# Softmax attention of a fused kernel: GpSimd, ScalarE and the first scores in another order, and each group's scores from the last block of queries to the first

## The chip, the cores and the metric

The kernel runs on one core of a Trainium2 chip. The metric is device time in microseconds. A core has TensorE (PE in the rows; PEld is its weight load), VectorE (DVE), ScalarE (ACT), GpSimd (POOL) and SyncE (SP), which here only issues transfers. Each engine takes its own instructions in order; between engines, semaphores set the order.

## The reference, cut to what matters

```python
x = x + linear_attention(layernorm(x))
x = x + experts(layernorm(x))
x = x + softmax_attention(layernorm(x))    # the stage that is changed
x = x + experts(layernorm(x))

# softmax_attention, T = 512 tokens, C = 256, 32 heads of 8, 4 batches
q, k, v = (split_heads(h @ W.T + b) for W, b in ((Wq, bq), (Wk, bk), (Wv, bv)))
q, k = rope(q), rope(k)                    # two rotations by tables
scores = q @ k.T / sqrt(8)                 # causal mask
out = softmax(scores) @ v
return out @ Wo.T + bo
```

## The kernel before

x (4 batches of 512 tokens, 16 tiles `n` of 128 tokens) stays in SBUF. The stage has three parts.

**Projections.** For each tile `n`, PE makes q and k in one PSUM bank (`qkv`, banks `p_ps[n % 3]`) and v in half of another (`s_ps`). DVE multiplies q and k by the rope tables (`rope(n)`, into `t1` and `t2`, two deep) and POOL adds the two products into `qkr`. Between them stand the transposes of the next batch (`transpose_x`, read by ACT in `read_x`), DVE's `ln_normalise` of a later batch, ACT's `read_v`, and POOL's addition of the output bias to x.

**Groups.** 4 heads of one batch make a group `G`; there are 32. q and k of a group are split in a high and a low part (`split`, on POOL; group 0 on DVE), transposed by PE (`stack`: s = 0 for q, s = 1 for k, through the one bank `t_ps`), and read out by ACT (`read_q`) and DVE (`read_k`); SP then spreads both over rows (`place_q`, `place_k`). A score (`score`, line 1899) is one matmul for a head and a block of 128 queries against all keys up to it, so 128, 256, 384 or 512 columns; `UNITS` is the order of the 16 scores of a group, block 0 first. DVE takes the maximum of each row (`maxima`, line 2163). With three banks `s_ps`, score `u` waits for maximum `u - 3`. When all 16 are there, DVE writes them into the stacked q (lines 2173 and 2175), PE transposes q once more (`neg`, line 1912), ACT reads it (`read_neg`, line 2272), and a second pass (`keys`, line 1930, and the mask, line 1932) gives scores minus maximum with keys in rows. ACT exponentiates them, and PE multiplies by v (`weigh`, line 1943), whose copy with a column of ones is POOL's (`place_v`). `out_tokens` transposes the result back, and DVE divides (`normalise`).

**Slots.** `slot(G)` on PE, ACT and DVE is written out as 16 steps: the scores and `neg` of group G + 1, the stacks of G + 2, the keys of G and the end of G - 1. `STACK_AT` puts the stacks of q and k at steps 3 and 11, `NEG_AT` puts `neg` at 14. The 16 scores go to steps 0 to 11. Slots 3 to 28 are a loop of two slots a turn; POOL has a loop of its own, `split(G)` and then `place_v(G)`. `split(G)` waits until `neg(G - 2)` is done, and `place_v(G)` until group G - 2 is weighed.

After the last slot come the output projection and the second expert stage.

Of the kernel before, what the change touches and what calls it, by code (L numbers as in the profile page):

```python
# [21 lines left out]
P = 128  # L22
# [1630 lines left out]
def softmax_attention(nc, c):  # L1653
# [11 lines left out]
    UNITS = [(t, h) for t in range(BT) for h in range(HG)]  # L1665
# [8 lines left out]
    STACK_AT, READ_Q_AT, READ_K_AT = [3, 11], 4, 14  # L1674
    LAST_AT, OUT_AT, NORMALISE_AT = 1, 7, 10
    SCORE_STEPS, NEG_AT = 12, 14
    STACK_FIRST = [4, 11]
    with ExitStack() as ctx:
# [37 lines left out]
        t1, t2 = (spare[:, j * 4 * D:(j + 1) * 4 * D].rearrange("p (r s d) -> p r s d", r=2, s=2) for j in range(2))  # L1716
# [43 lines left out]
        def k_bank(G):  # L1760

            return p_ps[1] if at(G, 0) or at(G, 1) else t_ps

        def x_banks(b):

            return (p_ps[2], s_ps[2]) if b == NB else (o_ps, t_ps)
# [65 lines left out]
        def _(pe):  # L1832
            def transpose_x(b):

                pe.wait_ge(normalised, b + 1)
                if b > 0:
                    pe.wait_ge(xT_done, b)
                if b == NB:
                    pe.wait_ge(added, NT - BT)
                for k in range(KD):  # L1840
                    for i in range(BT):
                        last = nc.tensor.transpose(x_banks(b)[k][:, i * P:(i + 1) * P], c.xn[:, i, k * P:(k + 1) * P],
                                                   c.ident[:, :])
                last.then_inc(xT_ps, 1)

            def qkv(b, i):

                n = b * BT + i
                if i == 0:
                    pe.wait_ge(xT_done, b + 1)  # L1850
                if n == 0:
                    pe.wait_ge(w_loaded, 16)
                    pe.wait_ge(bias_set, 1)
                if n >= NPB:
                    pe.wait_ge(rope_a, n - NPB + 1)
                x = xT[b % 2]
                for k in range(KD):
                    nc.tensor.matmul(p_ps[n % NPB][:, :], x[:, k, i * P:(i + 1) * P], w[:, k, 0:2 * D],
                                     start=(k == 0), stop=False)
                nc.tensor.matmul(p_ps[n % NPB][:, :], ones[:, :], bias_rows[:, 0:2 * D], start=False, stop=True)\  # L1860
                    .then_inc(qk_ps, 1)
                if n >= 2 * NSB and n % 2 == 0:
                    pe.wait_ge(v_read, n // 2 - NSB + 1)
                bank = s_ps[n // 2 % NSB][:, (n % 2) * D:(n % 2 + 1) * D]
                for k in range(KD):
                    nc.tensor.matmul(bank, x[:, k, i * P:(i + 1) * P], w[:, k, 2 * D:3 * D],
                                     start=(k == 0), stop=False)
                nc.tensor.matmul(bank, ones[:, :], bias_rows[:, 2 * D:3 * D], start=False, stop=True).then_inc(v_ps, 1)

            def stack(G, par, s):  # L1870

                bank = k_bank(G) if s == 1 else t_ps
                if s == 0:
                    pe.wait_ge(stacked, G + 1)
                if at(G, 0) or at(G, 1):
                    if at(G, 1):
                        pe.wait_ge((q_stacked, k_stacked)[s], G)
                elif s == 0:
                    pe.wait_ge(neg_done, G - 1)
                elif not at(G, 2):  # L1880
                    pe.wait_ge(normed, G - 2)
                else:
                    pe.wait_ge(q_stacked, G + 1)
                for i in range(BT):
                    last = nc.tensor.matmul(bank[:, i * P:(i + 1) * P].bitcast(F32R),
# [16 lines left out]
            def neg(G, par):  # L1902

                pe.wait_ge(halved, G + 1)
                if at(G, 0):
                    pe.wait_ge(q_stacked, G + 2)
                elif at(G, NG - 1):
# [106 lines left out]
            transpose_x(0)  # L2014
            for n in range(NT):
                qkv(n // BT, n % BT)
                if n % BT == 1 and n // BT + 1 < NB:
                    transpose_x(n // BT + 1)
            pe.wait_ge(xT_done, NB)
            pe.wait_ge(rope_a, NT)  # L2020
            pe.wait_ge(v_read, NT // 2)
            pe.wait_ge(consts, 4)
            stack(0, 0, 0)
            stack(0, 0, 1)
            for u in range(NU):
                score(0, 0, u)
                if u in STACK_FIRST:
                    stack(1, 1, STACK_FIRST.index(u))
            neg(0, 0)
            pe.wait_ge(k_stacked, 2)  # L2030
# [4 lines left out]
            for n in range(NT - BT, NT):  # L2035
# [3 lines left out]
                if n == NT - BT:  # L2039
                    transpose_x(NB)  # L2040

        @block.gpsimd
        def _(pool):
# [30 lines left out]
            pool.wait_ge(out_loaded, 32)  # L2074
            for n in range(NT):
# [4 lines left out]
                nc.gpsimd.tensor_tensor(dst, t1[:, n % 2, :, :], t2[:, n % 2, :, :], ALU.add).then_inc(rope_done, 1)  # L2080
                if i == BT - 1:
                    pool.wait_ge(normalised, b + 1)
                    apart(pool, c)
                    xs = c.x[:, b * BT:(b + 1) * BT, :]
                    nc.gpsimd.tensor_tensor(xs, xs, bias_o[:, :].unsqueeze(1).to_broadcast([P, BT, D]), ALU.add)\
                        .then_inc(biased_o, 1)
            split(nc.gpsimd, pool, 1, 1)
            pool.wait_ge(v_read, NT // 2)
            place_v(0, 0)
            place_v(1, 1)  # L2090
            with pool.Fori(0, NG // 2 - 1) as t:
                for p in range(2):
                    split(nc.gpsimd, pool, 2 * t + p + 2, p)
                    place_v(2 * t + p + 2, p)

        @block.vector
        def _(dve):
# [20 lines left out]
            def ln_normalise(b, past=0):  # L2118

                dve.wait_ge(rstd_done, past + b + 1)  # L2120
                if past + b > 0:
                    dve.wait_ge(xT_ps, past + b)
# [8 lines left out]
            def rope(n):  # L2131

                i, r = n % BT, n % 2
                if n >= 2:
                    dve.wait_ge(rope_done, n - 1)
                dve.wait_ge(qk_ps, n + 1)
                for s in range(2):
                    q4 = p_ps[n % NPB][:, s * D:(s + 1) * D].rearrange("p (h d) -> p h d", d=BD)
# [8 lines left out]
            def read_k(G, par):  # L2147

                dve.wait_ge(stack_ps, 2 * G + 2)
                if not (isinstance(G, int) and G < 2):  # L2150
                    dve.wait_ge(k_placed[par], 32 * (G - par))
                nc.vector.tensor_copy(ks[:, par, :], k_bank(G)[:, :]).then_inc(k_stacked, 1)

            def maxima(G, par):

                for u in range(NU):
                    qi, h = UNITS[u]
                    if u == 0 and not at(G, 0):
                        dve.wait_ge(halved, G)
                    dve.wait_ge(scored, G * NU + u + 1)  # L2160
                    apart(dve, c)
                    bank = s_ps[u % NSB][:, 0:(qi + 1) * P]
                    nc.vector.tensor_tensor_reduce(bank, bank, mask_s[:, S - (qi + 1) * P:S], -1.0, 3e38, ALU.add, ALU.min,  # L2163
                                                   nmax[:, qi, h:h + 1]).then_inc(maxed, 1)
                    if at(G, 0) and u == STACK_FIRST[1]:
                        read_k(1, 1)
                    if u == NORMALISE_AT and not at(G, 0) and not at(G, 1):
                        normalise(G - 2)
                    if u == READ_K_AT and not at(G, 0) and not at(G, NG - 1):
                        read_k(G + 1, 1 - par)  # L2170
# [25 lines left out]
            def slot(G, par):  # L2196
                if not at(G, NG - 1):
                    maxima(G + 1, 1 - par)
# [20 lines left out]
            for n in range(NT):  # L2219
                rope(n)  # L2220
                if n % BT == BT - 1 and n // BT + 2 < NB:
                    ln_normalise(n // BT + 2)
# [5 lines left out]
            dve.wait_ge(zeroed, 1)  # L2228
            dve.wait_ge(consts, 4)
            dve.wait_ge(rope_done, NT)  # L2230
            split(nc.vector, dve, 0, 0)
            read_k(0, 0)
            maxima(0, 0)
# [9 lines left out]
        def _(act):  # L2243
            def read_x(b):

                act.wait_ge(xT_ps, b + 1)
                if 2 <= b < NB:
                    act.wait_ge(v_ps, (b - 1) * BT)
                for k in range(KD):
                    last = nc.scalar.activation(xT[b % 2][:, k, :], x_banks(b)[k][:, :], ACT.Copy)  # L2250
                last.then_inc(xT_done, 1)

            def read_v(j):
# [3 lines left out]
                for half in range(2):  # L2257
                    last = nc.scalar.activation(
                        v[:, b * NHG:(b + 1) * NHG, i + half, :],
                        s_ps[j % NSB][:, half * D:(half + 1) * D].rearrange("p (g d) -> p g d", g=NHG), ACT.Copy)  # L2260
                last.then_inc(v_read, 1)

            def read_q(G, par):
# [4 lines left out]
                nc.scalar.activation(qs[:, par, :], t_ps[:, :], ACT.Copy).then_inc(q_stacked, 1)  # L2268

# [49 lines left out]
            read_x(0)  # L2319
            ln_root(1, NB)  # L2320
            for b in range(NB):
                if b + 1 < NB:
                    read_x(b + 1)
                read_v(2 * b)
                read_v(2 * b + 1)
            for G in range(2):
                read_q(G, G)
            read_neg(0, 0)
            slots(act, slot)
            read_out(NG - 1)  # L2330
            ln_root(0, 1, NB)
            for n in range(NT - BT, NT):
                read_features(n)
                if n == NT - BT + 1:
                    read_x(NB)
# [124 lines left out]
```

## Time and profile before

| | us |
|---|---|
| median of 3 runs | 2138.31 |
| lowest and highest | 2135.35 and 2139.41 |
| the profiled execution: its time | 2131.46 |
| its span, first to last instruction | 2129.7 |

Times in the trace count from the start of the span. The stage runs from about 1066 us to 1653 us: projections until 1124.6 us, the first group's scores until 1147 us, 32 slots, and the output projection. The end of one slot and the start of the next can be told by ACT's `read_neg` (line 2272), once a slot: the first starts at 1147.38 us, the last at 1617.30 us. Idle time of an engine that nobody waits for costs nothing.

### The profile page before, as it was taken

How to read it: one execution, taken by the hardware profiler on the slowest of the kernel's cores; microseconds unless marked ns; L12 is line 12 of the kernel's file. 1: busy time of each engine (PE TensorE's matmuls, PEld its weight loads, DVE VectorE, ACT ScalarE, POOL GpSimd, SP SyncE). 2: the span in 40 equal slices, each digit the busy share in tenths (PEclk: the TensorE clock that was granted, in tenths of full speed). 3: DMA queues.
4: the chain of work that ended last, by engine and by line, in shares of the span. 5: the costliest groups of instructions: out<-in, count | busy, mean ns of one | idle time of the engine just before them, and what ended most of it. 6: DMA issues, size and time to landing. Idle time of an engine off the chain costs nothing. (4 is left out here: it accounts for less than half of the span.)

```text
span 2129.7 us, 31850 instructions
## 1 busy us (share of the span) xinstructions
PE 1931.3 (91%) x10704; PEld 1415.8 (66%) x10704; DVE 1303.5 (61%) x3066; ACT 846.8 (40%) x1363; POOL 312.1 (15%) x417
## 2 busy tenths in 40 slices
PE   5999999999879999999987888888888899999998
PEld 3666666666567788888754555555555777888887
DVE  4666666566577555555586666666654765555554
ACT  2333333333255434333313454445444554443342
POOL 1222222122000010001062111111110001000100
PEclk9999999999999999999997999999999999999999
DMA  9400000000124422311011111111110154223111
GB/s 335 120 1 1 1 1 0 0 1 1 57 61 116 112 81 62 96 46 52 14 52 28 32 30 31 27 30 31 30 31 10 53 127 104 86 57 97 51 44 54
DMA packets 66067, 115.02 MB, mean 54 GB/s; under 512 B 14250, under 2 KB 30762, under 8 KB 65580
## 3 DMA queue, kind: packets, MB, share of 16 engines
q1 hardware_dynamic: 65964, 113.66, 19.1%
q8 instruction: 63, 1.03, 0.2%
q14 instruction: 40, 0.33, 0.1%
HBM read 82.76 MB, written 24.04 MB: 50 GB/s over the span
## 5 line engine op out<-in xcount | busy, mean ns | idle before, releaser
L2163 DVE CUSTOM_DVE_ANT_0 b_ps_scores<-b_ps_scores,b_mask_wide 128x384 f32<-128x384 f32 (+3 forms) x512 | 247.0, 509 | 166.8 <-PE b_ps_scores L1899 164.8
L2295 ACT ACTIVATE b_exp<-b_ps_by_keys 128x512 f32<-128x512 f32 (+1 forms) x352 | 190.6, 561 | 238.3 <-PE b_ps_by_keys L1932 238.1
L1899 PE MATMUL b_ps_scores<-b_k_stack,b_q_stack_one 128*128 128x384 f32 (+3 forms) x512 | 188.8, 410 | 6.8 <-DMA b_q_stack_one<-b_q_stack 4.8
L1634 POOL CAST f_low_rank_stack<-f_soft_stack 64x1024 fp32r<-64x1024 f32 x64 | 71.6, 1118 | 800.4 <-PE f_ps_up L1116 661.6
L536 POOL TENSOR_TENSOR a_roped<-a_roped,a_rope_sin 128x512 f32<-128x512 f32 x80 | 123.8, 1547 | 413.3 <-DVE a_rope_sin L435 413.3
L1503 ACT ACTIVATE f_hidden_high<-f_gated 128x512 fp32r<-128x512 f32 (+1 forms) x120 | 75.8, 632 | 245.4 <-DVE f_gated L1291 122.8
L307 PE MATMUL a_ps_proj<-xT,a_w_qkv 128*128 128x512 f32 x320 | 153.3, 603 | 4.7 <-DVE a_rope_sin L435 4.6
L1503 ACT ACTIVATE f_low_rank_stack<-xT 64x1024 fp32r<-64x1024 f32 x128 | 135.0, 1055 | 54.2 <-DVE xT L1331 52.6
L1930 PE MATMUL b_ps_by_keys<-b_q_stack_neg,b_k_stack_one 128*128 128x256 f32 (+3 forms) x512 | 154.9, 354 | 0.5 <-ACT b_q_stack_neg L2272 0.3
L1297 DVE TENSOR_TENSOR f_hidden_low<-f_gated,f_hidden_high 128x512 fp32r<-128x512 f32 (+1 forms) x120 | 82.7, 690 | 109.1 <-ACT f_hidden_high L1503 108.6
L1899 PEld LDWEIGHTS b_ps_scores<-b_k_stack,b_q_stack_one 128*128 128x128 f32 x512 | 97.4, 206 | 74.8 <-DVE b_neg_max L2163 39.4
L1133 PE MATMUL f_ps_y<-f_w_high,f_hidden_high 128*128 128x256 f32 (+1 forms) x480 | 137.2, 286 | 1.6 <-DVE f_hidden_low L1297 1.4
L1133 PE MATMUL f_ps_y<-f_w_high,f_hidden_low 128*128 128x256 f32 (+1 forms) x480 | 135.5, 282 | 0.0
L371 PE MATMUL a_ps_y<-a_w_out,a_out_features 128*128 128x256 f32 x512 | 131.2, 379 | 0.7 <-ACT a_out_features L584 0.7
L1337 DVE TENSOR_TENSOR f_low_rank_stack<-xT,f_low_rank_stack 64x512 fp32r<-64x512 f32 x128 | 87.9, 686 | 71.5 <-ACT f_low_rank_stack L1503 71.5
L371 PEld LDWEIGHTS a_ps_y<-a_w_out,a_out_features 128*128 128x128 f32 x512 | 94.5, 190 | 51.2 <-issue 43.5
L1280 DVE TENSOR_TENSOR f_gated<-f_gated,f_scalar_rows 128x512 f32<-128x512 f32 (+1 forms) x96 | 66.2, 689 | 101.2 <-ACT f_gated L1525 101.2
L1525 ACT ACTIVATE f_gated<-f_ps_gate 128x512 f32<-128x512 f32 (+1 forms) x120 | 71.2, 593 | 126.0 <-PE f_ps_gate L1116 120.3
L1098 PE MATMUL f_ps_gate<-f_xT_high,f_w_high 128*128 128x512 f32 (+1 forms) x240 | 96.4, 402 | 16.2 <-DVE w_low L1443 16.2
L1930 PEld LDWEIGHTS b_ps_by_keys<-b_q_stack_neg,b_k_stack_one 128*128 128x128 f32 x512 | 94.0, 199 | 24.1 <-issue 19.9
L433 DVE TENSOR_TENSOR a_roped<-a_ps_proj,a_cos 128x512 f32<-128x512 f32 x80 | 55.4, 692 | 86.9 <-PE a_ps_proj L307 84.6
L341 PE MATMUL a_ps_out<-a_state,a_q_features 128*128 128x129 f32 x384 | 78.9, 287 | 27.8 <-DVE a_masked_scores L453 27.8
(278 smaller groups left out, 4694.5 us busy)
## 6 DMA issues: line engine op xcount, KB each, us to landing
f_scalar_rows<-scalars SPq DMA_DIRECT2D x64, 256.0 KB
soft_rows<-f_softT SPq DMA_DIRECT2D x8, 1024.0 KB, 7.1
f_soft_rows<-soft_rows SPq DMA_DIRECT2D x32, 256.0 KB, 3.2
b_k_stack_one<-b_k_stack SPq DMA_DIRECT2D x128, 64.0 KB, 2.0
f_scalar_rows<-scalars SPq DMA_DIRECT2D x64, 96.0 KB, 2.5
b_q_stack_one<-b_q_stack SPq DMA_DIRECT2D x128, 48.0 KB
w_copy<-in_w1p SPq DMA_DIRECT2D x1, 4800.0 KB, 26.7
e_first_layer<-in_w SPq DMA_DIRECT2D x1, 3840.0 KB, 38.5
```

The costliest lines, as they stand in the source:

```text
L307: last = nc.tensor.matmul(bank[:, :], w[:, k, lo:lo + HD], c.xT[:, k, :], start=(k == 0), stop=(k == KD - 1))
L371: last = nc.tensor.matmul(y[ch // 2][:, (ch % 2) * D:(ch % 2 + 1) * D], o[:, ch % 2, h, :], wo[:, g * REP + h, :], start=(g == 0 and h == ...
L536: nc.gpsimd.tensor_tensor(t1[:, r, :], t1[:, r, :], t2[:, r, :], ALU.add).then_inc(summed, 1)
L1098: last = nc.tensor.matmul(bank[at % 2][0:r, :], ws[w][:, k, lo:lo + r], xs[:, j, k, :], start=(k == 0 and i == 0), stop=(g == 0 and k == K ...
L1133: last = nc.tensor.matmul(y[i // 2][:, (i % 2) * D:(i % 2 + 1) * D], hs[at % 2][0:r, i * P:(i + 1) * P], ws[w][0:r, n, 0:D], start=(n == 0 ...
L1297: nc.vector.tensor_tensor(hl[at % 2][0:r, :], sg[at % 2][0:r, :], hh[at % 2][0:r, :].bitcast(F32), ALU.subtract).then_inc(h_low, 1)
L1337: nc.vector.tensor_tensor(pt[other, m, side, 0, :], fa[own, side, :], pt[own, m, side, 0, :].bitcast(F32), ALU.subtract).then_inc(a_low, 1)
L1503: return nc.scalar.activation(out, in_, ACT.Copy)
L1899: nc.tensor.matmul(s_ps[u % NSB][:, 0:N], qz[:, par, h, qi * P:(qi + 1) * P], ks[:, par, 0:N], start=True, stop=True).then_inc(scored, 1)
L1930: nc.tensor.matmul(bank[:, h, :], kz[:, par, h0 + h, kj * P:(kj + 1) * P], qn[:, par, kj * P:S], start=(h == 0), stop=False, skip_group_ch ...
L2163: nc.vector.tensor_tensor_reduce(bank, bank, mask_s[:, S - (qi + 1) * P:S], -1.0, 3e38, ALU.add, ALU.min, nmax[:, qi, h:h + 1]).then_inc(m ...
L2295: nc.scalar.activation(ex[:, kj % 2, h0:h0 + nh, 0:N], p_ps[u % NPB][:, 0:nh * N].rearrange("p (h n) -> p h n", h=nh), ACT.Exp)\
```

## The change

- `UNITS` is reversed: a group's scores, and the maxima with them, go from the last block of queries (512 columns) to the first (128).
- POOL's loop is `split(G)`, then `place_v(G - 1)`. The additions of the output bias (`bias_x`) leave the projections for the first two slots.
- The read of the stacked k goes from DVE to ACT, at step 11 (`READ_K_AT`), and k always goes through `t_ps`.
- The first scores: stacks of groups 0 and 1, and the 16 scores of group 0 with their maxima, are put among the projections of tiles 6 to 14 (`FIRST_AT`, `FIRST_SCORES`). For this q and k of a projection have two banks in place of three, v has `p_ps[2]` alone, the transposes of x go in two parts, `t1` and `t2` are four deep (`RING`), and DVE prepares the masks before the first rope and splits group 0 after `rope(5)`. POOL splits group 1 after tile 6.

```diff
-    UNITS = [(t, h) for t in range(BT) for h in range(HG)]
+    UNITS = [(t, h) for t in reversed(range(BT)) for h in range(HG)]
...
-    STACK_AT, READ_Q_AT, READ_K_AT = [3, 11], 4, 14
+    STACK_AT, READ_Q_AT, READ_K_AT = [3, 11], 4, 11
...
-    STACK_FIRST = [4, 11]
+    FIRST_AT = {6: (0, 0), 7: (0, 1), 8: (1, 0), 9: (1, 1)}
+    FIRST_SCORES = {9: [0], 10: [1, 2, 3], 11: [4, 5, 6], 12: [7, 8, 9], 13: [10, 11, 12], 14: [13, 14, 15]}
+    RING = 4
...
# PE
-                if n >= NPB:
-                    pe.wait_ge(rope_a, n - NPB + 1)
+                if n >= 2:
+                    pe.wait_ge(rope_a, n - 1)
...
+                if n in FIRST_AT:
+                    G, s = FIRST_AT[n]
+                    stack(G, G, s)
+                for u in FIRST_SCORES.get(n, []):
+                    score(0, 0, u)
+            neg(0, 0)
...
# POOL
-            split(nc.gpsimd, pool, 1, 1)
             pool.wait_ge(v_read, NT // 2)
             place_v(0, 0)
-            place_v(1, 1)
-            with pool.Fori(0, NG // 2 - 1) as t:
+            for G in range(2, 4):
+                split(nc.gpsimd, pool, G, G % 2)
+                place_v(G - 1, 1 - G % 2)
+                bias_x(2 * G - 4)
+                bias_x(2 * G - 3)
+            with pool.Fori(0, NG // 2 - 2) as t:
                 for p in range(2):
-                    split(nc.gpsimd, pool, 2 * t + p + 2, p)
-                    place_v(2 * t + p + 2, p)
+                    split(nc.gpsimd, pool, 2 * t + p + 4, p)
+                    place_v(2 * t + p + 3, 1 - p)
+            place_v(NG - 1, 1)
...
# DVE
-                    if u == READ_K_AT and not at(G, 0) and not at(G, NG - 1):
-                        read_k(G + 1, 1 - par)
...
             for n in range(NT):
                 rope(n)
+                if n == BT + 1:
+                    dve.wait_ge(zeroed, 1)
+                    dve.wait_ge(rope_done, BT)
+                    split(nc.vector, dve, 0, 0)
                 if n % BT == BT - 1 and n // BT + 2 < NB:
                     ln_normalise(n // BT + 2)
...
+                for u in FIRST_SCORES.get(n, []):
+                    maximum(0, 0, u)
+            halves(0, 0)
...
# ACT, in slot(G)
+                    if u == READ_K_AT and not last and not at(G, NG - 2):
+                        read_k(G + 2, par)
```

The order of instructions shows it at three places. First POOL, from the projections into its loop: `b_stack_tokens` is `split`, `b_v_ones` is `place_v`, `x_resident` the output bias. Before:

```order
L2085 TENSOR_TENSOR x_resident<-x_resident,b_bias_out 128x1024
L1783 CAST b_stack_tokens<-b_qk_roped 128x16x8 x4
L1788 TENSOR_TENSOR b_stack_tokens<-b_qk_roped,b_stack_tokens 128x16x8 x2
L2049 COPY b_v_ones<-b_v 128x16x8 x2
L2091 UNCONDITIONAL_BRANCH
L2091 ISA
```

And with the change:

```order
L2043 COPY b_v_ones<-b_v 128x16x8
L1782 CAST b_stack_tokens<-b_qk_roped 128x16x8 x4
L1787 TENSOR_TENSOR b_stack_tokens<-b_qk_roped,b_stack_tokens 128x16x8 x2
L2043 COPY b_v_ones<-b_v 128x16x8
L2074 TENSOR_TENSOR x_resident<-x_resident,b_bias_out 128x1024 x2
L1782 CAST b_stack_tokens<-b_qk_roped 128x16x8 x4
L1787 TENSOR_TENSOR b_stack_tokens<-b_qk_roped,b_stack_tokens 128x16x8 x2
L2043 COPY b_v_ones<-b_v 128x16x8
```

Each copy of v has moved behind the split of the next group. Second PE, the end of a slot from step 8 on: `b_ps_scores` the scores of the next group, `b_ps_by_keys` keys and mask, `b_ps_transposed` the stack of k and then `neg`. Before:

```order
L1899 MATMUL b_ps_scores<-b_k_stack,b_q_stack_one 128x384
L1930 MATMUL b_ps_by_keys<-b_q_stack_neg,b_k_stack_one 128x256 x2
L1932 MATMUL b_ps_by_keys<-b_mask_by_keys,b_ident_bf 128x2x128
L1899 MATMUL b_ps_scores<-b_k_stack,b_q_stack_one 128x512 x3
L1930 MATMUL b_ps_by_keys<-b_q_stack_neg,b_k_stack_one 128x256 x2
L1932 MATMUL b_ps_by_keys<-b_mask_by_keys,b_ident_bf 128x2x128
L1899 MATMUL b_ps_scores<-b_k_stack,b_q_stack_one 128x512
L1885 MATMUL b_ps_transposed<-b_ident_f32r,b_stack_tokens 128x128 x4
L1943 MATMUL b_ps_out<-b_exp,b_v_ones 32x384 x4
L1930 MATMUL b_ps_by_keys<-b_q_stack_neg,b_k_stack_one 128x128 x4
L1932 MATMUL b_ps_by_keys<-b_mask_by_keys,b_ident_bf 128x512
L1912 MATMUL b_ps_transposed<-b_ident_f32r,b_stack_tokens 128x128 x4
```

And with the change:

```order
L1895 MATMUL b_ps_scores<-b_k_stack,b_q_stack_one 128x256
L1924 MATMUL b_ps_by_keys<-b_q_stack_neg,b_k_stack_one 128x256 x2
L1926 MATMUL b_ps_by_keys<-b_mask_by_keys,b_ident_bf 128x2x128
L1895 MATMUL b_ps_scores<-b_k_stack,b_q_stack_one 128x128 x3
L1924 MATMUL b_ps_by_keys<-b_q_stack_neg,b_k_stack_one 128x256 x2
L1926 MATMUL b_ps_by_keys<-b_mask_by_keys,b_ident_bf 128x2x128
L1895 MATMUL b_ps_scores<-b_k_stack,b_q_stack_one 128x128
L1881 MATMUL b_ps_transposed<-b_ident_f32r,b_stack_tokens 128x128 x4
L1937 MATMUL b_ps_out<-b_exp,b_v_ones 32x384 x4
```

Every step has the same work except for the width of its scores: the wide ones now stand in steps 0 to 5. Third PE, the projections of tiles 9 and 10 (`b_w_qkv`), where the stacks and the first scores now stand; before, all of these came after the last projection:

```order
L1840 MATMUL b_ps_out<-ident,x_normalised 128x128 x4
L1881 MATMUL b_ps_transposed<-b_ident_f32r,b_stack_tokens 128x128 x4
L1895 MATMUL b_ps_scores<-b_k_stack,b_q_stack_one 128x512
L1856 MATMUL b_ps_by_keys<-b_w_qkv,xT 128x512 x2
L1858 MATMUL b_ps_by_keys<-b_bias_rows,b_ones 128x512
L1864 MATMUL b_ps_by_keys<-b_w_qkv,xT 128x256 x2
L1866 MATMUL b_ps_by_keys<-b_bias_rows,b_ones 128x256
L1840 MATMUL b_ps_out<-ident,x_normalised 128x128 x4
L1895 MATMUL b_ps_scores<-b_k_stack,b_q_stack_one 128x512 x3
```

One score follows tile 9 and three follow tile 10, with a part of the next batch's transposes ahead of each.

## Rows read from the trace of the kernel before

**Rows 1.** Stretches: us; busy PE, PEld, DVE, ACT, POOL (instructions); TensorE clock, DMA, GB/s.
```profile
1072.94:1124.60 51.66, 51.62 (x184) 32.42 (x184) 39.25 (x114) 7.76 (x21) 34.94 (x28) 0.97 0.03 11
1124.60:1136.42 11.82, 1.25 (x9) 1.07 (x9) 6.01 (x15) 1.26 (x3) 5.99 (x10) 0.62 0.08 19
...
1147.38:1617.30 469.92, 406.17 (x2797) 245.36 (x2801) 295.14 (x1144) 226.82 (x434) 64.26 (x210) 0.94 0.12 30
...
1574.81:1591.14 16.33, 14.03 (x95) 8.37 (x98) 9.71 (x37) 7.40 (x14) 2.17 (x7) 0.90 0.12 28
1591.14:1605.40 14.26, 12.24 (x95) 7.43 (x99) 9.37 (x37) 7.21 (x14) 2.11 (x7) 1.00 0.14 34
1605.40:1617.30 11.90, 11.58 (x87) 6.72 (x91) 8.67 (x36) 6.79 (x14) 0.29 (x1) 1.00 0.09 23
```

**Rows 2.** Waits in the 31 slots: total us, times, longest us.
```profile
PEld b_ps_transposed L1885 <- POOL b_stack_tokens L1788: 49.4, 29, 1.9
...
PEld b_ps_scores L1899 <- DVE b_neg_max L2163: 37.0, 89, 0.8
...
PEld b_ps_transposed L1912 <- DVE b_stack_tokens L2175: 25.8, 31, 0.8
```

**Rows 3.** Timeline of PE in two slots: start, us, instruction, [idle before].
```profile
1595.85 0.54 PE L1885 MATMUL b_ps_transposed<-b_ident_f32r,b_stack_tokens 128*128 128x128 f32 x4 [1.43 <-POOL b_stack_tokens L1788]
...
1601.89 0.50 PE L1899 MATMUL b_ps_scores<-b_k_stack,b_q_stack_one 128*128 128x512 f32 x1
1602.23 0.46 PE L1885 MATMUL b_ps_transposed<-b_ident_f32r,b_stack_tokens 128*128 128x128 f32 x4
1602.61 0.85 PE L1943 MATMUL b_ps_out<-b_exp,b_v_ones 128*32 128x384 f32 x8
...
1604.84 0.53 PE L1912 MATMUL b_ps_transposed<-b_ident_f32r,b_stack_tokens 128*128 128x128 f32 x4 [0.55 <-DVE b_stack_tokens L2175]
...
1605.87 0.44 PE L1899 MATMUL b_ps_scores<-b_k_stack,b_q_stack_one 128*128 128x128 f32 x2
1606.14 0.45 PE L1930 MATMUL b_ps_by_keys<-b_q_stack_neg,b_k_stack_one 128*128 128x512 f32 x1
...
1610.26 0.42 PE L1899 MATMUL b_ps_scores<-b_k_stack,b_q_stack_one 128*128 128x384 f32 x1
```

**Rows 4.** Timeline of PEld, the weights of the fifteenth score of a slot.
```profile
1613.61 0.19 PEld L1899 LDWEIGHTS b_ps_scores<-b_k_stack,b_q_stack_one 128*128 128x128 f32 x1 [0.47 <-DVE b_neg_max L2163]
```

**Rows 5.** Timeline of POOL in one slot.
```profile
1593.50 0.29 POOL L2049 COPY b_v_ones<-b_v 128x128 f32 x1 [13.59 <-PE b_ps_out L1943]
...
1594.94 0.86 POOL L1788 TENSOR_TENSOR b_stack_tokens<-b_qk_roped,b_stack_tokens 128x128 fp32r<-128x128 f32 x2 [0.18 <-POOL b_stack_tokens L1783]
```

**Rows 6.** Instructions of DVE by form, from 1156 to 1610 us: busy us, mean ns.
```profile
L2163 DVE CUSTOM_DVE_ANT_0 b_ps_scores<-b_ps_scores,b_mask_wide 128x512 f32<-128x512 f32 x120 | 80.6, 713 | 0.0
...
L2163 DVE CUSTOM_DVE_ANT_0 b_ps_scores<-b_ps_scores,b_mask_wide 128x384 f32<-128x384 f32 x118 | 65.2, 576 | 28.3 <-PE b_ps_scores L1899 27.9
L2163 DVE CUSTOM_DVE_ANT_0 b_ps_scores<-b_ps_scores,b_mask_wide 128x256 f32<-128x256 f32 x120 | 49.4, 445 | 60.0 <-PE b_ps_scores L1899 60.0
L2163 DVE CUSTOM_DVE_ANT_0 b_ps_scores<-b_ps_scores,b_mask_wide 128x128 f32<-128x128 f32 x120 | 35.8, 300 | 67.6 <-PE b_ps_scores L1899 66.2
```

**Rows 7.** Timeline of DVE at the end of a slot and the next start.
```profile
1602.99 0.69 DVE L2152 CAST b_k_stack<-b_ps_transposed 128x512 fp32r<-128x512 f32 x1
...
1606.37 0.30 DVE L2163 CUSTOM_DVE_ANT_0 b_ps_scores<-b_ps_scores,b_mask_wide 128x128 f32<-128x128 f32 x1 [1.59 <-PE b_ps_scores L1899]
```

**Rows 8.** Timeline of all engines between the projections and the first slot.
```profile
1125.21 0.22 DVE L2223 CAST b_mask_by_keys<-b_masks_f 128x128 bf16<-128x128 f32 x1
...
1127.06 2.55 DVE L1783 CAST b_stack_tokens<-b_qk_roped 128x128 fp32r<-128x128 f32 x4 [0.16 <-DVE b_mask_wide L2227]
...
1130.39 0.72 PE L1885 MATMUL b_ps_transposed<-b_ident_f32r,b_stack_tokens 128*128 128x128 f32 x4 [5.77 <-DVE b_stack_tokens L1788]
...
1136.42 0.91 PE L1899 MATMUL b_ps_scores<-b_k_stack,b_q_stack_one 128*128 128x128 f32 x3 [4.80 <-DMA b_q_stack_one<-b_q_stack]
```

More of the change, by code:

```diff
@@ L1832, in _, with transpose_x @@
         def _(pe):
[L1833 removed]
+            def transpose_x(b, k):
                 pe.wait_ge(normalised, b + 1)
[L1836 to L1837 removed]
+                if 0 < b < NB:
+                    pe.wait_ge(xT_done, KD * b + k)
                 if b == NB:
                     pe.wait_ge(added, NT - BT)
[L1840 to L1843, printed above, removed]
+                for i in range(BT):
+                    last = nc.tensor.transpose(x_bank(b, k)[:, i * P:(i + 1) * P], c.xn[:, i, k * P:(k + 1) * P],
+                                               c.ident[:, :])
                 last.then_inc(xT_ps, 1)
@@ L2012, in slot @@
                             project_out(u - 3)
-            transpose_x(0)
+            transpose_x(0, 0)
+            transpose_x(0, 1)
             for n in range(NT):
                 qkv(n // BT, n % BT)
-                if n % BT == 1 and n // BT + 1 < NB:
-                    transpose_x(n // BT + 1)
-            pe.wait_ge(xT_done, NB)
+                if n % BT in (1, 2) and n // BT + 1 < NB:
+                    transpose_x(n // BT + 1, n % BT - 1)
+                if n == 6:
+                    pe.wait_ge(consts, 4)
+                if n in FIRST_AT:
[4 more added lines that the diff above has]
+            neg(0, 0)
             pe.wait_ge(rope_a, NT)
             pe.wait_ge(v_read, NT // 2)
[L2022 to L2030, printed above, removed]
             slots(pe, slot)
@@ L2039, in _ @@
                 if n == NT - BT:
-                    transpose_x(NB)
+                    for k in range(KD):
+                        transpose_x(NB, k)
         @block.gpsimd
@@ L2145, in rope, with maximum, halves @@
                 last.then_inc(rope_a, 1)
[L2147 to L2168, printed above, removed]
-                    if u == READ_K_AT and not at(G, 0) and not at(G, NG - 1):
-                        read_k(G + 1, 1 - par)
+            def maximum(G, par, u):
+                qi, h = UNITS[u]
+                if u == 0 and not at(G, 0):
+                    dve.wait_ge(halved, G)
+                dve.wait_ge(scored, G * NU + u + 1)
+                apart(dve, c)
+                bank = s_ps[u % NSB][:, 0:(qi + 1) * P]
+                nc.vector.tensor_tensor_reduce(bank, bank, mask_s[:, S - (qi + 1) * P:S], -1.0, 3e38, ALU.add, ALU.min,
+                                               nmax[:, qi, h:h + 1]).then_inc(maxed, 1)
+            def halves(G, par):
                 dve.wait_ge(maxed, (G + 1) * NU)
@@ L2197, in slot @@
                 if not at(G, NG - 1):
-                    maxima(G + 1, 1 - par)
+                    for u in range(NU):
+                        maximum(G + 1, 1 - par, u)
+                        if u == NORMALISE_AT and not at(G, 0):
+                            normalise(G - 1)
+                    halves(G + 1, 1 - par)
                     return
@@ L2227, in _ @@
             nc.vector.tensor_copy(mask_s[:, S - P:S], maskf[:, 0, :]).then_inc(consts, 1)
-            dve.wait_ge(zeroed, 1)
             dve.wait_ge(consts, 4)
+            for n in range(NT):
+                rope(n)
+                if n == BT + 1:
+                    dve.wait_ge(zeroed, 1)
+                    dve.wait_ge(rope_done, BT)
+                    split(nc.vector, dve, 0, 0)
+                if n % BT == BT - 1 and n // BT + 2 < NB:
+                    ln_normalise(n // BT + 2)
+                for u in FIRST_SCORES.get(n, []):
+                    maximum(0, 0, u)
+            halves(0, 0)
             dve.wait_ge(rope_done, NT)
-            split(nc.vector, dve, 0, 0)
-            read_k(0, 0)
-            maxima(0, 0)
             slots(dve, slot)
@@ L2243, in _, with read_x @@
         def _(act):
-            def read_x(b):
-                act.wait_ge(xT_ps, b + 1)
+            def read_x(b, k):
+                act.wait_ge(xT_ps, KD * b + k + 1)
                 if 2 <= b < NB:
                     act.wait_ge(v_ps, (b - 1) * BT)
-                for k in range(KD):
-                    last = nc.scalar.activation(xT[b % 2][:, k, :], x_banks(b)[k][:, :], ACT.Copy)
-                last.then_inc(xT_done, 1)
+                nc.scalar.activation(xT[b % 2][:, k, :], x_bank(b, k)[:, :], ACT.Copy).then_inc(xT_done, 1)
             def read_v(j):
@@ L2268, in read_q, with read_k @@
                 nc.scalar.activation(qs[:, par, :], t_ps[:, :], ACT.Copy).then_inc(q_stacked, 1)
+            def read_k(G, par):
+                act.wait_ge(stack_ps, 2 * G + 2)
+                if not (isinstance(G, int) and G < 2):
+                    act.wait_ge(k_placed[par], 32 * (G - par))
+                nc.scalar.activation(ks[:, par, :], t_ps[:, :], ACT.Copy).then_inc(k_stacked, 1)
             def read_neg(G, par):
@@ L2318, in _ @@
             ln_root(0, 1)
-            read_x(0)
+            for k in range(KD):
+                read_x(0, k)
             ln_root(1, NB)
[L2321 to L2327, printed above, removed]
+            for n in range(NT):
+                if n % 2 == 1:
+                    read_v(n // 2)
+                if n % BT in (1, 2) and n // BT + 1 < NB:
+                    read_x(n // BT + 1, n % BT - 1)
+                if n in FIRST_AT:
+                    G, s = FIRST_AT[n]
+                    (read_q, read_k)[s](G, G)
             read_neg(0, 0)
+            act.wait_ge(rope_done, NT)
             slots(act, slot)
@@ L2334, in _ @@
                 if n == NT - BT + 1:
-                    read_x(NB)
+                    for k in range(KD):
+                        read_x(NB, k)
 def build(nc, dram):
```

73 lines of the change are left out of this document (33 added, 40 removed).

## The prediction

> **What bounds the kernel now.** I read the busy times by stretch first [rows 1]. From the first to the last `read_neg` there are 31 slots in 469.92 us, 15.16 us each. No engine is full: PE is busy 406.17 us, DVE 295.14, ACT 226.82, POOL 64.26. PE's share is the highest, and its instructions stand in one fixed order, so the question is where that order stops. The last three rows of the group are three slots in a row. Two alike take 16.33 and 14.26 us, and what differs is the granted clock, 0.90 against 1.00. The last one stacks nothing and takes 11.90 us. The waits say where PE stops [rows 2]: on POOL's `split` before the stack of q (49.4 us, 29 times), on DVE's maxima before a score (37.0 us), on DVE's last step before `neg` (25.8 us). The timelines show one slot of each kind of wait. PE is idle 1.43 us before the stack of q and 0.55 us before `neg` [rows 3], and the weights of the fifteenth score wait 0.47 us for a bank [rows 4]. POOL shows why the first wait exists [rows 5]: it sits idle 13.59 us until `place_v` may run, copies v at 1593.50 us, and only then splits, until 1595.80. PE starts 0.05 us later. `split` itself needed nothing from that slot. Ahead of the slots, PE does 1.25 us of work in the 11.82 us after the last projection, at a mean clock of 0.62 [rows 1]: it waits 5.77 us for the split of group 0 and 4.80 us for the transfer of q [rows 8].
>
> **The change, part by part.**
>
> *POOL's order.* `split(G)` now stands behind `place_v(G - 2)`, whose wait ended a slot earlier, so it starts when `neg` ends. From the start of `neg` that is 0.53 us [rows 3], then 2.0 us for the split (2.30 less 0.29 of copy [rows 5]), and I allow 0.3 us of hand-over: 2.8 us. PE comes to the stack later than that: 1.03 us from `neg` to the next first score (1604.84 to 1605.87 [rows 3]), and then at least 3 us of the slot, since step 3 lies past the middle of the 4.39 us from the first score to the eleventh (1605.87 to 1610.26) and those scores become wider. So 4.0 against 2.8: the wait of 1.43 us a slot goes. If the cover were gone, for instance with a split twice as long, 0.8 us would come back.
>
> *Scores from the wide end.* The work of PE does not change over a slot, since the same 16 scores are done. At the end of the slot the last score is 128 columns. DVE needs 0.50 us to start on it (1605.87 to 1606.37 [rows 3, 7]), then 0.30 [rows 6], then some 0.6 for the two small steps and their hand-over: 1.4 us. PE now takes 2.95 us from its last score to `neg` (1601.89 to 1604.84), of which 0.55 is the wait; less 0.20 for the narrower score, 2.2 remain. So DVE is done first, and the 0.55 before `neg` and the 0.47 before the fifteenth score both go. The price is at the start of the slot, where score `u` waits for maximum `u - 3` of a wide score. PE would reach the eleventh score after 4.39 us plus 0.80 (four scores at 0.34 in place of 0.14: 1601.89 to 1602.23, and half of 1605.87 to 1606.14 [rows 3]), plus some 0.24 for the next four, less 0.12 for the two after, plus 0.38 for the stack (1602.23 to 1602.61): 5.7 us. DVE starts 0.7 us after the first score and needs, by busy time over count [rows 6], 4 x 0.67 and 4 x 0.55 to the end of the eighth maximum: 5.6, with its read-out 5.7. They arrive together. I take 0.2 us of new waits a slot; the bounds are nothing and 0.8 (a tenth of a microsecond on each of the eight).
>
> *The read of k* takes 0.69 us off DVE [rows 7] and puts one more copy on ACT, which is busy 7.3 us a slot (226.82 over 31). It lies between the exponentials of steps 10 and 12, and PE weighs meanwhile. I cost it at nothing; without that cover it would be about its own 0.69. SP's order of transfers stays.
>
> *A slot, summed* at full clock: 14.26 - 1.43 - 0.55 - 0.47 = 11.81, plus 0.2 = 12.0 us. The other road: 11.90 for the slot without stacks, plus two stacks at 0.38, less its own wait of 0.47, is 12.2.
>
> *The clock.* At 14.26 us each, 31 slots would be 442 us; the other 28 of the 469.92 are low clock. The dip comes in every second slot, and PE's long idle stretch there is the one before the stack. The last slot, with a short wait before `neg` and no such stretch, ran at 1.00 in 11.90 us. So I let the dips go with the wait. The Trainium skill says otherwise for a case near this one (TensorE: Matmul & The Clock Gate, "A second HAM failure mode: psum-queue depth-cycling"): short idles between groups of matmuls, as the PSUM banks go round, can be enough to make the clock swing between 1.2 and 2.4 GHz. By that rule the new short waits for banks would keep the dips. The last slot had such waits without a dip, which speaks against it here, and two slots alike, of which one dips, leave it open.
>
> So 31 x 12.0 = 372 us in place of 470: **98 us**.
>
> *The first scores.* From the first projection to the first `read_neg` are 74.4 us (1072.94 to 1147.38). With the change PE does the projections (51.66), four stacks (1.5), sixteen scores (four of each width at about 0.34, 0.27, 0.20 and 0.14: 3.8), `neg` and its read (1.1) without a gap of its own: 58.1 us. DVE does not bound that: 39.25 busy now, plus 7.7 of maxima [rows 6], 3.1 of split, 1.9 of masks (1125.21 to 1127.06 [rows 8]), 0.4: 52.3. New waits: the masks now precede the first rope, and with two banks the third projection waits for it, 1.9 plus some 0.6; and one split of some 3 us stands between two ropes, of which PE can cover up to one tile by the second bank, say 1.3 left. 62 us, so **12 us** gained; bounds 4 (the maxima each hold up the next projection) and 15. POOL's four additions of the output bias go into the first two slots, where it idles 13.59 us [rows 5]: nothing.
>
> Sum: 110 us off the profiled run's 2131.46 gives 2021.5. The median of the runs is 6.85 above that run, so I say 2028.
>
> **The rivals.**
>
> *The clock still dips in every second slot.* Against the last slot's row stands that one of two like slots dips. Price 1.9 to 2 us in 15 slots, 29: 2057. Chance 0.10.
>
> *DVE becomes what PE waits for at the start of a slot.* For it: the two arrive together by my sum. Price at the upper bound, 0.6 us more in 31 slots, 19: 2047. Chance 0.12.
>
> *The split comes no earlier.* If POOL were held by something other than `place_v`, the 1.43 us and the dips stay; only DVE's waits and the first scores are gained, 12 + 31 x 0.8 = 37: 2101. Rows 5 name only `place_v`. Chance 0.03.
>
> *Slower: the transfer of q becomes the bound.* The first score of the next slot needs the four transfers of `place_q`. ACT has read q some 5.6 us after a slot's first score, and in the one place where PE waited for this transfer it took up to 4.80 us [rows 8], so it lands at 10.4 of 12.0. The path must grow by 1.6 us before it holds PE at all, and then each further microsecond costs 31. It passes the time before at a path of 4.8 + 1.6 + 3.6 = 10.0 us (110 us over 31 slots is 3.6), and at 10.2 us the kernel is some 6 us slower, 2144. Slots that are shorter bring the transfers closer, which speaks for it; the DMA share of 0.12 speaks against a doubling. Chance 0.03.
>
> **How the numbers follow.** My forecast has 0.70, and 0.02 is left for no change. Its own range is 2016 (slots of 11.8, 15 us at the start, some run-to-run spread) to 2040 (0.3 us more a slot). Two of the rivals that are faster lie up to 2057, so the range is 2014 to 2057. A measurement here can tell about 0.2%, 4 us, from no change. Faster by more than that 0.95, within 0.02, slower 0.03.
>
> **What the next profile would show.** PE's wait for `b_stack_tokens` of POOL before the stack is gone, and so is that before `neg`. Slots last 11.8 to 12.3 us at clock 1.00, none alternate. Waits of scores for maxima are below 0.3 us a slot and lie in steps 2 to 7, not 9 to 11. The first `read_neg` comes some 62 us after the first projection. A slot of 12.5 us or more with waits on `b_neg_max`, a clock under 0.95, or a wait on `b_q_stack_one` would each show one of the rivals, and prove me wrong in that step.

## The result, and the profile after

The changed kernel takes 2034.43 us (median of 4, 2032.28 to 2036.02), the kernel before 2138.86 beside it: ratio 0.951, 95% interval 0.9489 to 0.9531, 104.4 us less. The forecast was 2028, in a range of 2014 to 2057. The profiled run took 2036.02 us; the two profiled runs differ by 95.4.

Stretches of the changed kernel (columns as in [rows 1]): from the first projection to the first `read_neg`, the 31 slots, two slots in a row.

```profile
1074.97:1138.26 63.29, 59.43 (x221) 38.28 (x222) 47.87 (x166) 10.94 (x27) 31.03 (x32) 0.92 0.09 27
1138.26:1518.25 379.99, 371.19 (x2801) 224.52 (x2800) 269.14 (x1114) 239.69 (x463) 75.89 (x217) 1.00 0.15 37
1383.63:1395.95 12.32, 12.02 (x99) 7.27 (x91) 8.72 (x36) 7.74 (x17) 2.21 (x8) 1.00 0.15 37
1395.95:1408.24 12.29, 12.01 (x99) 7.28 (x91) 8.72 (x36) 7.73 (x17) 2.16 (x8) 1.00 0.15 37
```

Against [rows 1] the slots give 89.9 us (469.92 less 379.99) and the first scores 11.1 (74.44 less 63.29). The clock is 1.00 and slots no longer alternate. PE is busy 371 of 380 us: it is now what bounds a slot. The gains make 101 and the profiles differ by 95.4; the rest lies outside both stretches, where the change does little but split the transposes of x in two. The first projection starts 2.0 us later, and the stretch behind the last `read_neg` is 3.6 longer (516.0 against 512.4). In the twelve profiles of this study (one of each program) the start lies between 1072.9 and 1077.3 and the last stretch between 512.4 and 519.0, the kernel before at the low end of both: its profiled run was a quick one.

The waits in the slots: [rows 2] shows those of PE's weight loads. PE's own in the kernel before, in which its matmuls stand idle, are of two kinds but for one of 0.3 us:

```profile
PE b_ps_transposed L1885 <- POOL b_stack_tokens L1788: 45.5, 29, 1.8
PE b_ps_transposed L1912 <- DVE b_stack_tokens L2175: 16.6, 31, 0.6
```

I call the first the stack wait: PE waits for POOL's `split` before it can stack q. In the changed kernel, first PE's own, then the weight loads', then POOL's:

```profile
PE b_ps_scores L1895 <- DVE b_neg_max L2157: 6.4, 32, 0.2
...
PEld b_ps_scores L1895 <- DVE b_neg_max L2157: 39.8, 102, 0.8
...
POOL b_stack_tokens L1782 <- PE b_ps_transposed L1906: 260.8, 29, 9.4
```

The stack wait and PE's wait before `neg` are gone. Weights of scores wait for banks as long as before (39.8 against 37.0 us), yet PE itself loses only 6.4 us to it. POOL's `split` now waits for `neg`, which costs nothing. One slot on PE, from the `neg` at its start, and POOL beside it (as [rows 3, 5]):

```profile
1382.68 0.65 PE L1906 MATMUL b_ps_transposed<-b_ident_f32r,b_stack_tokens 128*128 128x128 f32 x4
...
1387.23 0.51 PE L1881 MATMUL b_ps_transposed<-b_ident_f32r,b_stack_tokens 128*128 128x128 f32 x4
...
1392.60 0.33 PE L1895 MATMUL b_ps_scores<-b_k_stack,b_q_stack_one 128*128 128x128 f32 x1 [0.20 <-DVE b_neg_max L2157]
...
1394.99 0.64 PE L1906 MATMUL b_ps_transposed<-b_ident_f32r,b_stack_tokens 128*128 128x128 f32 x4
```

```profile
1383.59 1.01 POOL L1782 CAST b_stack_tokens<-b_qk_roped 128x128 fp32r x4 [9.33 <-PE b_ps_transposed L1906]
1384.78 0.88 POOL L1787 TENSOR_TENSOR b_stack_tokens<-b_qk_roped,b_stack_tokens 128x128 fp32r<-128x128 f32 x2 [0.18 <-POOL b_stack_tokens L1782]
1386.26 0.29 POOL L2043 COPY b_v_ones<-b_v 128x128 f32 x1 [0.60 <-PE b_ps_out L1937]
```

`neg` starts at 1382.68. The split ends at 1385.66, 3.0 us later (2.8 forecast); PE comes to the stack at 1387.23, after 4.55 us (4.0 forecast), and doesn't stop. The only wait of PE left in this slot is 0.20 us before the fifteenth score.

### The profile page after: what moved, and what is told of

Read it like the earlier page. It is cut to its first block and busy times, and to the rows that moved or that the text cites. A ratio compares the mean times of both kernels' runs of the same rounds, so it can differ in the third digit from the quotient of the medians.

```text
span 2034.2 us, 31842 instructions
## 1 busy us (share of the span) xinstructions
PE 1900.2 (93%) x10704; PEld 1399.1 (69%) x10704; DVE 1270.7 (62%) x3034; ACT 862.1 (42%) x1395; POOL 313.2 (15%) x417
## 5 line engine op out<-in xcount | busy, mean ns | idle before, releaser
L2157 DVE CUSTOM_DVE_ANT_0 b_ps_scores<-b_ps_scores,b_mask_wide 128x256 f32<-128x256 f32 (+3 forms) x512 | 240.3, 518 | 104.0 <-PE b_ps_scores L1895 97.6
L1895 PE MATMUL b_ps_scores<-b_k_stack,b_q_stack_one 128*128 128x256 f32 (+3 forms) x512 | 180.9, 386 | 8.6 <-DVE b_neg_max L2157 6.4
L1924 PE MATMUL b_ps_by_keys<-b_q_stack_neg,b_k_stack_one 128*128 128x256 f32 (+3 forms) x512 | 146.2, 337 | 0.6 <-ACT b_q_stack_neg L2275 0.6
L1895 PEld LDWEIGHTS b_ps_scores<-b_k_stack,b_q_stack_one 128*128 128x128 f32 x512 | 91.1, 192 | 64.7 <-DVE b_neg_max L2157 39.8
L1924 PEld LDWEIGHTS b_ps_by_keys<-b_q_stack_neg,b_k_stack_one 128*128 128x128 f32 x512 | 84.8, 189 | 31.0 <-ACT b_exp L2298 19.8
```

The costliest lines, as they stand in the source:

```text
L1895: nc.tensor.matmul(s_ps[u % NSB][:, 0:N], qz[:, par, h, qi * P:(qi + 1) * P], ks[:, par, 0:N], start=True, stop=True).then_inc(scored, 1)
L1924: nc.tensor.matmul(bank[:, h, :], kz[:, par, h0 + h, kj * P:(kj + 1) * P], qn[:, par, kj * P:S], start=(h == 0), stop=False, skip_group_ch ...
```

## The experiments

Each run stood beside runs of the kernel before on the same chip (medians 2139.0 to 2139.9). "Slot" is the mean of slots 7 to 28 of its profile, "dips" the slots after the first at a clock below 0.95; "first scores" is the stretch from the first projection to the first `read_neg`. Code is cut to what matters.

| program | us | ratio, 95% | slot | dips | first scores |
|---|---|---|---|---|---|
| before | 2138.9 | | 15.34 | 14 | 74.4 |
| GpSimd's order alone | 2067.20 | 0.966 (0.9644–0.9676) | 12.81 | 0 | 74.5 |
| reversed units alone | 2097.51 | 0.980 (0.9786–0.9819) | 13.98 | 2 | 75.1 |
| these two | 2054.10 | 0.960 (0.9586–0.9618) | 12.43 | 0 | 75.9 |
| first scores alone, additions early | 2132.87 | 0.997 (0.9958–0.9983) | 15.30 | 14 | 60.4 |
| first scores alone | 2124.21 | 0.992 (0.9902–0.9945) | 15.25 | 15 | 59.9 |
| changed | 2034.43 | 0.951 (0.9489–0.9531) | 12.31 | 0 | 63.3 |
| changed, GpSimd's old order, old units | 2101.77 | 0.982 (0.9795–0.9843) | 14.40 | 9 | 60.4 |
| changed, DVE reads k | 2036.11 | 0.952 (0.9506–0.9532) | 12.38 | 0 | 63.4 |
| changed, old units | 2034.60 | 0.951 (0.9498–0.9524) | 12.26 | 0 | 62.0 |
| changed, prologue mended | 2033.38 | 0.951 (0.9492–0.9518) | 12.31 | 0 | 57.8 |
| the same, twelfth score earlier | 2028.37 | 0.948 (0.9467–0.9493) | 12.13 | 0 | 57.8 |

**GpSimd's order alone**, in the kernel before:

```
-    place_v(1, 1)
-    for each group G from 2:  split(G);  place_v(G)
+    for each group G from 2:  split(G);  place_v(G - 1)
+    place_v(NG - 1, 1)
```

> The kernel before with GpSimd's order of the change alone (split of a group ahead of the copy of v of the group before it); scores narrow end first, DVE reads k, first scores after the projections. My theory, by the prediction's steps: the wait of 1.43 us before the stack of q goes, and the low clock of every second slot goes with it, so slots fall from 15.16 us in the mean to 14.26 - 1.43 = 12.8, 31 of them save 72 us, and the time is 2066. Rival: the low clock has another cause (the short waits for banks and before neg, which stay here); then only the wait goes, 45 to 49 us, slots still alternate, and the time is 2091.

The theory met it: 2067.20, and every slot but the first at clock 1.00. In that profile PE's wait before `neg` over the 31 slots, then DVE and PE at the end of a slot:

```profile
PE b_ps_transposed L1912 <- DVE b_stack_tokens L2178: 16.5, 31, 0.6
```

```profile
1419.04 0.69 DVE L2155 CAST b_k_stack<-b_ps_transposed 128x512 fp32r<-128x512 f32 x1
1419.64 0.69 DVE L2166 CUSTOM_DVE_ANT_0 b_ps_scores<-b_ps_scores,b_mask_wide 128x512 f32<-128x512 f32 x1
```

```profile
1420.88 0.53 PE L1912 MATMUL b_ps_transposed<-b_ident_f32r,b_stack_tokens 128*128 128x128 f32 x4 [0.55 <-DVE b_stack_tokens L2178]
```

The stack wait is gone; the wait before `neg` stayed whole. What it waits for is a last maximum of 0.69 us on DVE, with DVE's copy of k (0.69 us) ahead of it. Which of the two is to blame is the next question.

**The units reversed alone**, in the kernel before:

```
-    UNITS = [(t, h) for t in range(BT) for h in range(HG)]
+    UNITS = [(t, h) for t in reversed(range(BT)) for h in range(HG)]
```

> The kernel before with the units in reversed order alone (wide scores first); GpSimd's order as before. My theory: the waits before neg (0.55 us) and for the fifteenth score (0.47) go, and the wide scores that now stand between the last weighing of a group and the next stack of q (some 0.8 us more of PE work) hide part of the stack wait, which shrinks from 1.43 to about 0.6 us. Slots of 14.26 - 1.02 - 0.8 = 12.4 at full clock, and the dips go or stay with the length of the idle stretch: 2053 without dips, 2081 with them. Rival: the two edits are independent, the stack wait stays at 1.4 us with its dips, and only 1.02 us a slot go: 2107.

Between the theories: 2097.51. The waits of PE:

```profile
PE b_ps_transposed L1885 <- POOL b_stack_tokens L1788: 35.1, 29, 1.4
PE b_ps_scores L1899 <- DVE b_neg_max L2163: 6.6, 32, 0.3
```

The stack wait shrank from 1.57 us (45.5 over 29) to 1.21, not to 0.6; the wait before `neg` went. With the two together dips fell from 14 slots to 2.

**Both of these**, in the kernel before.

> The kernel before with GpSimd's order and the reversed units; DVE still reads k after the fifteenth maximum, and the first scores stand after the projections. My theory: DVE's copy of k (0.69 us) now lies between the stack of k and the last maximum, where with wide scores first PE has little left to hide it, so it holds neg by about 0.6 us a slot: slots of 12.9, the prologue as before, 2139 - 31 x 2.3 = 2068. Rival, as the prediction costed it: the move of the copy to ACT is worth nothing, slots of 12.3, 2050.

My new theory fell and the prediction's cost held: 2054.10. With wide scores first, DVE's copy of k is followed by a narrow maximum and PE's wait before `neg` is gone.

**The read of k back on DVE**, in the changed kernel:

```
-    ACT, step 11:                 read_k(G + 2)
+    DVE, behind maximum u = 14:   read_k(G + 2)   (the fifteenth)
```

> The changed kernel with the read of k in the slots back on DVE, after the fifteenth maximum; all else as changed. The prediction cost the move to ACT at nothing: then 2034 within 3 us, slots of 12.26. From the run with GpSimd's order and reversed units in the kernel before, whose slots are 12.40 with DVE reading k: 0.14 us a slot, 4 us, so 2038. Rival that I held before that run: DVE's copy of 0.69 us holds neg in full, 0.6 us in 30 slots, 2052.

**The units in the old order**, in the changed kernel.

> The changed kernel with the units in the old order (narrow scores first), all else as changed. By the prediction's terms the waits before neg and for the fifteenth score come back (0.55 + 0.47) and 0.2 us of new waits go: slots of 12.26 + 0.82 = 13.1, 2060. By the pair of runs in the kernel before (12.82 to 12.40 with the units reversed) the reversal is worth only 0.42 us a slot, since the weights of the fifteenth score wait beside a running matmul: slots of 12.7, 2047.

These two give the answer. With DVE reading k the time is 2036.11, near the prediction's cost of nothing. Slots with GpSimd's new order: narrow first 12.81 us with DVE reading k and 12.26 with ACT; wide first 12.43 (12.38 in the changed kernel) and 12.31. Either edit removes the wait before `neg`; the second one done is worth at most 0.12 us a slot. With old units the time is 2034.60 against 2034.43, and both theories of that run were wrong: the reversal, given ACT's read, is worth nothing that can be measured. All of PE's waits in the 31 slots of the run with old units:

```profile
PE b_ps_by_keys L1924 <- ACT b_q_stack_neg L2275: 0.5, 1, 0.5
PE b_ps_transposed L1906 <- DVE b_stack_tokens L2166: 0.3, 1, 0.3
```

**The first scores alone**: the changed kernel with GpSimd's old order, old units and DVE's read. In the first try I left the additions of the output bias among the first splits.

> The changed kernel with its slots put back as before (GpSimd's old order, units from the narrow end, DVE reads k after the fifteenth maximum), so that the first scores among the projections are all that is left of the change. My theory: 74.4 us from the first projection to the first neg read become some 63, the slots stay at 15.2 us in the mean and alternate, and the time is 2128. Rival: the earlier start only shifts a wait into the first slots (the transfers of the first groups), and the time is within 4 us of 2139.

Its second and third slots took 21.2 and 20.9 us. POOL there:

```profile
1153.00 0.29 POOL L2043 COPY b_v_ones<-b_v 128x128 f32<-128x128 f32 x1 [12.60 <-PE b_ps_out L1937]
1153.25 4.66 POOL L2074 TENSOR_TENSOR x_resident<-x_resident,b_bias_out 128x1024 f32<-128x1024 f32 x2
1157.85 1.00 POOL L1782 CAST b_stack_tokens<-b_qk_roped 128x128 fp32r<-128x128 f32 x4
```

With `place_v` ahead, 4.66 us of additions stand between the late copy and the split that PE waits for. I moved them behind the last `place_v`:

```
-    bias_x(2 * G - 4);  bias_x(2 * G - 3)     in the first two groups
+    for b in range(NB):  bias_x(b)            behind the last place_v
```

> The first scores among the projections as all that is left of the change, as in the earlier run of that kind, but with GpSimd's four additions of the output bias behind the last copy of v, where in that run two pairs of them stood ahead of the splits of groups 3 and 4 and PE waited 11.9 us for those splits. Theory: first scores of 60 to 63 us as there, against 74.4 before, slots as before: 2124 to 2128. Rival: the two long slots had another cause than the additions, and the time stays at 2133.

2124.21: the first scores give 15.2 us by themselves, and the two long slots are gone.

**GpSimd's old order and old units in the changed kernel**, so that the stack wait stands without the one before `neg`:

> The changed kernel with GpSimd's old order (split behind the copy of v of the same group, the additions of the output bias last) and the units from the narrow end: ACT reads k, so the wait before neg should be gone, and the stack wait back. Theory: the low clock hangs on the stack wait alone: slots of 12.24 + 1.57 = 13.8 at full clock, alternating with some 15.7 where the wait is as long as in the kernel before, 14.7 in the mean, 2110. Rival: the low clock needs the wait before neg as well, slots of 13.8 throughout, 2082.

2101.77, between the theories. PE waits 45.5 us, 29 times, for the stack as in the kernel before, and 9 slots dip instead of 14. So the stack wait alone brings dips, and not in every slot that has it.

**Two steps of DVE moved in the prologue** (the stretch before the first slot), in the changed kernel:

```
     ln_normalise(1)
-    masks and identity copies
     for n in range(NT):
         rope(n)
+        if n == 1:  masks and identity copies
...
         maxima of the first scores
+        if n == NT - 2:  halves(0, 0)
-    halves(0, 0)
```

> The changed kernel with two steps of DVE moved in the prologue: the masks and identity copies behind the second rope, not ahead of the first, and the two halves of the first maxima ahead of the last rope. Theory: the third projection's wait for the first rope (2.33 us) goes, and with it the half clock at which that projection ran (some 3 us more than at full clock), and neg's wait of 1.05 us: first neg read 60 or 57 us after the first projection, time 2028 to 2031. Rival: DVE is what the projections wait for, so the 1.9 us of masks only hold a later projection, and the time stays within 1.5 us of 2034.

The stretch fell to 57.8 us as expected, but the first slot took 12.57 us instead of 11.80, a score in it waiting 0.72 us for DVE, and 2033.38 can't be told from 2034.43. Inconclusive for the time.

**The twelfth score ahead of the first weighing**, on top of that:

```
     out_tokens(G - 1)
+    score(G + 1, 1 - par, 11)
     weigh(G, par, 0)
```

> As the kernel with the two steps of DVE moved, and in the slots the twelfth score placed ahead of the first weighing (between the transposes of the output and that weighing) instead of behind it. Theory: DVE, which sits idle 0.75 us before the twelfth maximum, gets it earlier, so PE's wait of 0.20 us before the fifteenth score goes: 31 x 0.2 = 6 us, slots of 12.05, 2023 to 2025. Rival: PE is bound by its own work in the slot (11.97 us busy of 12.26), a score ahead of the weighing only pushes the exponentials behind it, and the slots stay at 12.26.

5.0 us less than the kernel it was added to, and the quickest of all: 2028.37. The theory's wait went and slots fell by 0.18 us, near its 0.2; the time lies above its 2023 to 2025, which counted on more from the prologue. Its slots:

```profile
1132.10:1507.35 375.25, 372.21 (x2801) 226.30 (x2801) 267.70 (x1115) 243.04 (x465) 76.55 (x217) 1.00 0.15 37
```

PE is idle 3 us in 31 slots, where it was 8.8 in the changed kernel.

## Why the prediction was right, and where not

*GpSimd's order and the clock: right.* Alone it gives 72.7 us. The prediction split that into 44 for the wait and 28 for the dips, one too small and one too large; that their sum held was luck. It took two slots as alike but for the clock, and 14.26 us for a slot at full clock. But stack waits of about 1.41 and 1.72 us alternate in the kernel before, and from the third slot on only slots with the long one dipped. A slot with the long wait at full clock takes 14.67 (in the profile of the first scores alone), so the mean at full clock is some 14.53 (14.39 and 14.67). From there to 12.81 the order is worth 1.72 a slot, 50 us over 29 slots, and 14 dips at 1.6 (16.3 less 14.67) the other 23. Of the 1.72, PE's idle time is 1.57; for the other 0.15 I have no row.

*The rival of the clock: false here.* In the changed kernel weights still wait 39.8 us for banks and the clock stays at 1.00. The rule of the Trainium skill that spoke for the rival (TensorE: Matmul & The Clock Gate, "A second HAM failure mode: psum-queue depth-cycling") speaks of idles between groups of matmuls as PSUM banks go round. This trace does not agree: six other kernels had such waits without a dip in the slots after the first. But nearly all of the 39.8 us lay beside running matmuls; PE itself was idle 32 times for 0.2 us. With GpSimd's order alone it was idle before each of 31 `neg`, 16.5 us in all, and no slot behind the first dipped either. Longer idles of this kind were not tested.

*Scores from the wide end, and the read of k: two edits for one wait.* "So DVE is done first, and the 0.55 before `neg` and the 0.47 before the fifteenth score both go" is true of the 0.55 when the reversal comes first: it took a slot from 12.81 to 12.43. Yet in this change the same wait goes by the read of k alone, and beside it the reversal gave nothing (slots of 12.26 us without it, 12.31 with it). "I cost it at nothing" held for the read of k beside the reversal (0.07 to 0.12 us a slot), but missed what it can do: with narrow scores first it is worth 0.55. I looked at what covers PE while ACT copies, not at what stood behind the copy on DVE: the last maximum, and so `neg`. The sum was hardly hurt because I counted the wait once.

*The slot: 12.0 forecast, 12.31 measured.* This step failed: the 0.47 should not have been taken off. It is a wait of a weight load; PE's own list of waits in the kernel before has no such row, and its row shows no gap where the weights waited until 1613.61 [rows 4]: three scores, the fifteenth the last of them, run on past that time.

```profile
1612.86 1.25 PE L1899 MATMUL b_ps_scores<-b_k_stack,b_q_stack_one 128*128 128x512 f32 x3
```

From one run to the next a slot is 14.53 - 1.72 - 0.55 + 0.05 (12.31 less 12.26, the reversal) = 12.31. The 0.47 makes 14.6 us over 31 slots. The slots fell short of 98 by only 8, since the reversal cost 0.05 a slot in all where 0.2 was forecast, and the first and last slots were shorter (11.80 and 11.82). The 0.2 us of new waits was right in size (6.4 over 32) and wrong in place: it stands before the fifteenth score, not in steps 2 to 7, since the maximum it needs waits for a twelfth score that PE issues behind a weighing of 1.07 us; issued ahead of it, in the last run above, it left no such wait.

*The first scores: 62 forecast, 63.3 in the profile*, 59.9 to 63.4 over the profiles that have the changed prologue unmended. The masks ahead of the first rope hold the third projection for 2.33 us (1.9 plus 0.6 forecast; 0.79 with the masks moved). The 1.3 us for the split does not appear among PE's waits. In its place PE waits 1.05 us before `neg`, and the third projection ran at the low clock, some 2.9 us that the forecast didn't have; so 62 was near partly by luck.

*The sum:* 110 forecast, 104.4 measured. The parts add up: 72.7 for GpSimd's order, 15.2 for the first scores, and 15.5 for the two edits against the wait before `neg` (12.81 to 12.31 us over 31 slots) make 103.

*The other rivals.* The split came earlier; no wait on `b_q_stack_one` appears in the slots; DVE was not the bound at their start.

## What to carry to other kernels

Order the steps of a helper engine by when each one's input is there, not by the group they belong to: here a copy that had to wait for late work held a split whose input was there, and the wait cost its own length and the clock behind it. When two edits are aimed at one wait, try them apart: either may do. Take off a slot only what its bounding engine itself waits; a wait of its weight loads may lie beside a running matmul.

## What the runs showed of the hardware

The clock can fall behind an idle stretch of PE, when PE is busy again. In a dipped slot of the kernel before PE was idle 1.72 us until 1579.97; then one microsecond after the other (columns as in [rows 1]):

```profile
1579.97 0.54 PE L1885 MATMUL b_ps_transposed<-b_ident_f32r,b_stack_tokens 128*128 128x128 f32 x4 [1.72 <-POOL b_stack_tokens L1788]
1580.80:1581.80 1.00, 1.00 (x7) 0.70 (x6) 0.82 (x5) 0.83 (x2) 0.00 (x0) 0.85 0.00 0
1581.80:1582.80 1.00, 1.00 (x4) 0.69 (x5) 1.00 (x4) 0.63 (x3) 0.00 (x0) 0.50 0.00 0
1582.80:1583.80 1.00, 1.00 (x6) 0.69 (x6) 0.74 (x4) 0.61 (x2) 0.00 (x0) 0.50 0.20 49
```

At 0.50 PE runs at 1.2 GHz instead of 2.4. The same idle stretch does not always bring it: of the slots with 1.72 us some dip and some don't. Nor is it always the longer one: in the first try at the first scores alone slots 26 and 28 dipped with stack waits of 1.43 us, while slots 27 and 29, with 1.72 and 1.70, stayed at 1.00. The third projection shows it in one place. In the changed kernel and in the first try at the first scores alone it waits alike for DVE's rope (`t1` and `t2` lie in `b_exp`):

```profile
1086.28 3.78 PE L1856 MATMUL b_ps_by_keys<-b_w_qkv,xT 128*128 128x512 f32 x4 [2.33 <-DVE b_exp L2145]
```

```profile
1088.31 1.98 PE L1856 MATMUL b_ps_by_keys<-b_w_qkv,xT 128*128 128x512 f32 x4 [2.33 <-DVE b_exp L2145]
```

The first ran at a granted clock of 0.50, the second at 1.00, and their stretches to the first `read_neg` differ by 2.9 us (63.29 and 60.40). In the changed kernel the clock was already falling in a microsecond in which PE did nothing:

```profile
1085.00:1086.00 1.00, 0.00 (x0) 0.00 (x0) 1.00 (x6) 0.00 (x0) 0.00 (x0) 0.66 0.00 0
```

What decides it stays open; in all the profiles here, no slot behind the first dipped without a stack wait.
